# Projection and paged attention on one core: value chunks apart, the norm in ScalarE's copy, negated queries

## The chip, the cores and the metric

The kernel runs on one core of a Trainium2 chip. The metric is the device time of one execution in microseconds. Engines: TensorE (PE; PEld is its weight load), VectorE (DVE), ScalarE (ACT), GpSimd (POOL) and SyncE (SP), which here only issues transfers.

## What is computed

32 sequences of 32 tokens with 512 features. One layer projects queries (32 heads of 128), keys and values (8 heads), normalizes queries and keys by their root mean square, turns them by position (rope), attends over 512 cached positions (16 pages of 32, of which the sequence's length is valid) and the 32 fresh ones, and projects the heads back. A second step adds a product with one of 16 small matrices per sequence.

```python
q = rope(rmsnorm(x @ Wq.T, q_norm_w), pos); k = rope(rmsnorm(x @ Wk.T, k_norm_w), pos)
v = x @ Wv.T
scores = einsum('bqhd,bkhd->bhqk', q, k_all) * SCALE
scores = where(valid, scores, -1e30)
o = einsum('bhqk,bkhd->bqhd', softmax(scores), v_all)
x = x + einsum('bse,de->bsd', o, Wo)
x = x + einsum('bct,bcd->bdt', x, W[condition])
```

## The kernel before

Three blocks run one after the other, each with its own program for every engine: `project`, `attend`, `finish`. Products that need fp32 accuracy are made of three products of rounded parts (hi x hi, hi x lo, lo x hi), so each operand is split: one engine rounds it (`w_hi`, `x_hi`, `k_hi`, `q_hi`), VectorE subtracts to get the rest (`*_lo`).

**project** works in units: 12 chunks of 512 weight columns times 8 tiles of 128 tokens, 96 units, in this order: two chunks of values (units 0 to 15), two of keys (16 to 31), eight of queries (32 to 95). One unit is 12 products of 128x512 on TensorE into one of four banks QP (L377 to 379; for units 0 to 3 interleaved by quarter of the data as it lands, L357). A value unit is then copied by ScalarE (L413) to `outb` and stored by SP. A key or query unit (a "turned" one) takes: ScalarE's square (L416) and copy to `raw` (L419); VectorE's sum of squares (L546), mean (L548), product with the cosines (L551) and sum (L563, for keys L557); POOL's two products with the sines (L461) and power -1/2 (L469); for keys also VectorE's multiplication by the norm (L560). A query's norm is kept in `q_rs` and used much later, as the scale of the exponential. Two units later TensorE transposes the four heads (L388), ScalarE copies them out (L432) and SP stores them to `kq_fresh` (L340). Beside this, ScalarE and VectorE split the next chunk's weights (L441, L538), SP loads the chunk after it and, in units 16 to 31, the first two sequences' pages. VectorE computes the angle tables (L495 to 525), ScalarE their sines (L405), before the first turned unit; POOL's first value gather waits for them. Semaphores order the engines; each engine's program is strictly in the order written.

At the end SP waits until the last query chunk's first tile is stored, then loads the fresh queries, keys and values of sequences 0 and 1 back from memory (L176, L177, L184).

**attend** has 256 units (sequence, key head; four query heads of 32 tokens side by side make the 128 rows). Per unit: POOL rounds the keys (L773), VectorE takes the rest (L850), TensorE makes the scores (L684 to 686), VectorE adds the mask and takes the row maximum (L865) and multiplies it by the negated scale to get the bias (L878), ScalarE takes the exponential with that bias and scale (L739), VectorE the reciprocal of the sum, ScalarE applies it (L746), TensorE transposes (L693), ScalarE copies (L729), TensorE multiplies by the values (L710). Every fourth unit adds the fresh tokens (L698, L733, L717). At its start VectorE splits the first queries (L832, L837) and moves the scales from token to head layout (`move_scales`, L809). **finish** is the output projection and the last step (L994 to L1002).

## Time and profile before

| | |
|---|---|
| time, median of 3 runs | 1139.36 us (1137.86 to 1139.52) |
| the profiled execution | 1142.14 us |
| its span | 1140.2 us, mean granted clock 0.989 |
| busy: PE / DVE / ACT / POOL | 1099.0 / 889.4 / 726.0 / 632.7 us |
| transfers | 238.20 MB, 208 GB/s of memory traffic |

The span goes from the first to the last instruction. Busy times of overlapping instructions are not added twice, and the ends of matrix products are modelled; the distance between starts is the surer measure. The granted clock is a share of TensorE's 2.4 GHz. "idle before <- X" names what released an instruction after an idle time.

### The profile page before, as it was taken

How to read it: one execution, taken by the hardware profiler on the slowest of the kernel's cores; microseconds unless marked ns; L12 is line 12 of the kernel's file. 1: busy time of each engine (PE TensorE's matmuls, PEld its weight loads, DVE VectorE, ACT ScalarE, POOL GpSimd, SP SyncE). 2: the span in 40 equal slices, each digit the busy share in tenths (PEclk: the TensorE clock that was granted, in tenths of full speed). 3: DMA queues.
4: the chain of work that ended last, by engine and by line, in shares of the span. 5: the costliest groups of instructions: out<-in, count | busy, mean ns of one | idle time of the engine just before them, and what ended most of it. 6: DMA issues, size and time to landing. Idle time of an engine off the chain costs nothing. (4 is left out here: it accounts for less than half of the span.)

```text
span 1140.2 us, 27530 instructions
## 1 busy us (share of the span) xinstructions
PE 1099.0 (96%) x7440; PEld 999.2 (88%) x7440; DVE 889.4 (78%) x2018; ACT 726.0 (64%) x1497; POOL 632.7 (55%) x727
## 2 busy tenths in 40 slices
PE   7989999999959999999999999999999999999998
PEld 5867788888849999999999999999999998888885
DVE  6289998888878888888888888888888885455545
ACT  4344555555538999999999999999999893000000
POOL 0177999888966666666666666666666560000000
PEclk9999999999978999999999999999999999999999
DMA  6555333333265878787878787888788852653521
GB/s 235 210 175 166 121 121 120 118 116 120 81 193 193 301 262 305 262 306 268 297 264 296 257 299 264 293 276 305 261 301 270 285 184 90 175 161 110 158 63 74
DMA packets 197562, 238.20 MB, mean 209 GB/s; under 512 B 18323, under 2 KB 162195, under 8 KB 196116
## 3 DMA queue, kind: packets, MB, share of 16 engines
q1 hardware_dynamic: 177554, 170.51, 45.8%
q0 software_dynamic: 18432, 67.12, 17.0%
q10 hardware_dynamic: 1538, 0.13, 0.1%
q8 instruction: 16, 0.26, 0.1%
q14 instruction: 22, 0.18, 0.0%
HBM read 197.84 MB, written 39.85 MB: 208 GB/s over the span
## 5 line engine op out<-in xcount | busy, mean ns | idle before, releaser
L710 PE MATMUL outT<-pT,v_raw 128*128 128x128 f32 x2048 | 272.3, 276 | 5.6 <-DMA v_raw<-in_v_c,row_now 5.5
L710 PEld LDWEIGHTS outT<-pT,v_raw 128*128 128x128 f32 x2048 | 248.7, 192 | 9.8 <-DMA v_raw<-in_v_c,row_now 9.6
L739 ACT ACTIVATE prob<-score,nbias,q_scale 128x544 f32<-128x544 f32 x256 | 215.8, 843 | 57.2 <-DVE nbias L878 55.0
L865 DVE CUSTOM_DVE_ANT_0 score<-scores,mask 128x544 f32<-128x544 f32 x256 | 184.6, 721 | 69.4 <-PE scores L686 54.4
L773 POOL TENSOR_SCALAR k_hi<-k_raw 128x544 fp32r<-128x544 f32 x256 | 197.7, 781 | 40.5 <-PE scores L686 27.4
L850 DVE TENSOR_TENSOR k_lo<-k_raw,k_hi 128x544 fp32r<-128x544 f32 x256 | 198.6, 776 | 5.3 <-POOL k_hi L773 3.0
L746 ACT ACTIVATE prob<-prob,rtotal 128x512 f32<-128x512 f32 x256 | 181.6, 709 | 0.0
L684 PE MATMUL scores<-k_hi,q_hi 128*128 128x272 f32 x512 | 170.3, 333 | 9.6 <-DVE q_lo L837 4.7
L165 POOL DMA_INDIRECT v_raw<-in_v_c,row_now x128 | 148.7, 1161 | 41.8 <-issue 28.7
L461 POOL TENSOR_TENSOR o_raw<-o_raw,v_raw 128x256 f32<-128x256 f32 x160 | 142.5, 911 | 27.4 <-ACT o_raw L419 26.8
L693 PE MATMUL probsT<-ident,prob 128*128 128x128 f32 x1024 | 154.1, 273 | 0.7 <-ACT pT L729 0.4
L377 PE MATMUL QP<-w_hi,x_hi 128*128 128x512 f32 x368 | 151.6, 412 | 1.0 <-DVE w_lo L538 1.0
L729 ACT COPY pT<-probsT 128x512 f32<-128x512 f32 x256 | 146.4, 572 | 6.1 <-PE probsT L693 4.9
L686 PE MATMUL scores<-k_hi,q_lo 128*128 128x272 f32 x512 | 149.2, 291 | 0.0
L685 PE MATMUL scores<-k_lo,q_hi 128*128 128x272 f32 x512 | 148.9, 291 | 0.0
L379 PE MATMUL QP<-w_hi,x_lo 128*128 128x512 f32 x368 | 145.0, 394 | 0.0
L378 PE MATMUL QP<-w_lo,x_hi 128*128 128x512 f32 x368 | 144.2, 392 | 0.0
L416 ACT ACTIVATE o_raw<-QP 128x512 f32<-128x512 f32 x80 | 47.9, 599 | 121.5 <-PE QP L379 121.5
L693 PEld LDWEIGHTS probsT<-ident,prob 128*128 128x128 f32 x1024 | 122.0, 141 | 1.4 <-ACT prob L746 0.6
L684 PEld LDWEIGHTS scores<-k_hi,q_hi 128*128 128x128 f32 x512 | 98.6, 192 | 10.9 <-DVE q_lo L837 5.1
L685 PEld LDWEIGHTS scores<-k_lo,q_hi 128*128 128x128 f32 x512 | 98.8, 193 | 0.0
L686 PEld LDWEIGHTS scores<-k_hi,q_lo 128*128 128x128 f32 x512 | 97.7, 191 | 0.0
(106 smaller groups left out, 1933.9 us busy)
## 6 DMA issues: line engine op xcount, KB each, us to landing
k_raw<-in_kT SPq DMA_DIRECT2D x512, 128.0 KB
kq_fresh<-o_raw SPq DMA_DIRECT2D x80, 256.0 KB, 2.3
q_raw<-kq_fresh SPq DMA_DIRECT2D x32, 512.0 KB, 4.5
heads_out<-o_out SPq DMA_DIRECT2D x32, 384.0 KB, 3.8
o_raw<-heads_out SPq DMA_DIRECT2D x6, 2048.0 KB, 9.5
wo_raw<-in_w_all SPq DMA_DIRECT2D x11, 1024.0 KB, 5.5
wo_raw<-in_woT SPq DMA_DIRECT2D x8, 1024.0 KB, 11.5
v_fresh_all<-o_raw SPq DMA_DIRECT2D x16, 256.0 KB, 2.3
```

What stands on the lines that cost most here:

```text
L165: nc.gpsimd.indirect_dma_start(sh.v_raw[:, par, c, :], None, v_c, bass.IndirectOffsetOnAxis(sh.row_now[:, par, c:c + 1], 0), bounds_check= ...
L377: nc.tensor.matmul(bank[:, :], x_hi[:, k, cols], w_hi[:, slot, k, :], start=(k == 0), stop=False)
L684: nc.tensor.matmul(out, hi, k_hi[:, p4, ks], start=True, stop=False)
L685: nc.tensor.matmul(out, hi, k_lo[:, p4, ks], start=False, stop=False)
L686: mm = nc.tensor.matmul(out, lo, k_hi[:, p4, ks], start=False, stop=True)
L693: tr = nc.tensor.transpose(TPa[:, c * P:(c + 1) * P], prob[:, quad2(v), head(v), c * P:(c + 1) * P], ident[:, :])
L710: mm = nc.tensor.matmul(out, v_raw[:, par, c, hd], pT[:, w.slot(2), c * P:(c + 1) * P], start=(head(w) == 0 and c == 0), stop=False, skip_ ...
L739: nc.scalar.activation(prob[:, quad2(u), head(u), :], score[:, u.slot(2), :], ACT.Exp, bias=nbias[:, u.slot(NS):u.slot(NS) + 1], scale=q_s ...
L746: nc.scalar.activation(part, part, ACT.Copy, scale=rtotal[:, quad2(x), head(x):head(x) + 1]).then_inc(pn_done, 1)
L773: nc.gpsimd.tensor_scalar(k_hi[:, p4, :].rearrange("p (n c) -> p n c", c=PSIZE), k_raw[:, par, :, h * PSIZE:(h + 1) * PSIZE], 1.0, 1.0, AL ...
L850: nc.vector.tensor_tensor(k_lo[:, p4, :].rearrange("p (n c) -> p n c", c=PSIZE), k_raw[:, par, :, h * PSIZE:(h + 1) * PSIZE], k_hi[:, p4, ...
L865: nc.vector.tensor_tensor_reduce(score[:, v.slot(2), :].rearrange("p (a c) -> p a c", a=2), SP_[v.slot(2)][:, :, 0:HALF], mask[:, :].rearr ...
```

## The change

- Order of chunks: values 0, keys, queries, values 1. The turned units are now 8 to 87; units 88 to 95 are the second value chunk. Values go to memory through buffers of their own (`v_out`) with semaphores of their own.
- The norm: the power moves ahead of the copy, and ScalarE's copy to `raw` becomes four copies of one head each with the norm as scale, one step later. POOL's and VectorE's rope products follow one step later, the sum two. The separate multiplication for keys is gone, `q_rs` too.
- The query weights of the norm are negated and the constants placed so that scores come out negated and scaled. VectorE takes the minimum, which is the exponential's bias as it is; the scale is the constant -1. `move_scales` and the bias product are gone.
- Transposes are made for two units at every second step, four and five units later.
- `hi_area` and `lo_area` are shared by the weights' even buffers in `project` and keys and first queries in `attend`. Behind the turned units `project` rounds and splits the first queries and the keys of attention's first three units (`READY`). Fresh queries and keys of sequences 0 and 1 are loaded at step 89, fresh values at 92.
- Start: weight quarters first, the tokens in two halves; nine small loads are issued by ScalarE; four fp32 products on zeros run first (`WARM`); the last group of interleaved products is x_lo, not w_lo.
- The row numbers for the mask (`key`) are loaded at the start of `attend`, and SP waits for all stores there before it loads output weights. `finish` uses `k_raw` for its token tiles.

```diff
+NS = 4
+READY = 3
+TURN_BACK = 5
+WARM = 4
...
+        self.hi_area = sb("hi_area", [P, NS * KEYS + QUAD * P], F32R)
...
+        self.k_hi = self.hi_area[:, 0:NS * KEYS].rearrange("p (n k) -> p n k", n=NS)
...
+        self.q_hi = self.hi_area[:, NS * KEYS:]
...
+        rs = sb("rs", [P, 2, 4])
         minus_half = sb("minus_half", [P, 4])
+        v_out = [sh.q_raw.rearrange("p a (b n) -> p (a b) n", n=NC_), sh.wo_raw[:, 0, :, :]]
+        warm = sh.v_raw[:, 1, VCH - 1, 0:NC_]
...
+            if u.n() < V0 or u.n() >= NU - TILES:
+                return "v"
+            return "k" if u.n() < V0 + KU else "q"
         def turned(u):
-            return u.n(-KU)
+            return u.n(-V0)
...
+                v = u.back(TURN_BACK)
+                if v.within(NU) and kind(v) != "v":
+                    o, tile = v.slot(4), v.j % TILES
+                    wait(sp, t_evac, turned(v) + 1)
+                    col = (v.base // TILES + (v.j // TILES - 1)) * P
                     dst = kq_f[tile * BT:(tile + 1) * BT, :, bass.ds(col, P)].rearrange("b d c -> d b c")
-                    src = outb[:, o, :].rearrange("p (b c) -> p b c", b=BT)
-                sp.dma_start(dst, src).then_inc(out_sent[o], 16)
-                if v.static() and v.n() == NU - TILES + 3:
-                    sp.wait_ge(out_sent[0], 16 * ((NU - TILES) // 4 + 1))
+                    sp.dma_start(dst, outb[:, o, :].rearrange("p (b c) -> p b c", b=BT)).then_inc(out_sent[o], 16)
+                if u.within(NU) and kind(u) == "v":
+                    o, tile = u.slot(4), u.j % TILES
+                    chunk, n = v_tile(u)
+                    wait(sp, v_evac, n + 1)
+                    sp.dma_start(v_f[tile * P:(tile + 1) * P, chunk * NC_:(chunk + 1) * NC_], v_out[chunk][:, o, :]).then_inc(v_sent[o], 16)
+                if u.static() and u.n() == NU - TILES - 1 + 2:
+                    for o in range(4):
+                        sp.wait_ge(v_sent[o], 16 * TILES // 4)
+                    sp.wait_ge(out_sent[0], 16 * ((NU - 3 * TILES) // 4 + 1))
+                    for b in range(2):
+                        load_fresh(nc, sh, kq_f, b, b)
...
+            pe.wait_ge(warm_set, 1)
+            for i in range(WARM):
+                nc.tensor.matmul(TP[0][:, :], warm[:, 0:P], warm[:, :], start=True, stop=True)
...
+                if u.slot(2) == 0:
+                    return
+                for v in (u.back(TURN_BACK), u.back(TURN_BACK - 1)):
+                    if not v.within(NU) or kind(v) == "v":
+                        continue
+                    if v.static() and v.n() == V0:
                         pe.wait_ge(ident_in, 16)
                     wait(pe, rp_done, turned(v) + 1)
-                    wait(pe, t_evac, v.n(-3))
-                    for h in range(4):
-                        tr = nc.tensor.transpose(TP[v.slot(4)][:, h * P:(h + 1) * P], rp[:, v.slot(4), h * D:(h + 1) * D], ident[:, :])
+                    wait(pe, t_evac, turned(v) - 3)
+                    rows = rp[:, v.slot(4), :]
+                    for r in range(4):
+                        tr = nc.tensor.transpose(TP[v.slot(4)][:, r * P:(r + 1) * P], rows[:, r * P:(r + 1) * P], ident[:, :])
                     tr.then_inc(t_done, 1)
...
+            for bl in range(BT):
+                src = seq_tile[bl * TILES:(bl + 1) * TILES].partition_broadcast(S)
+                act.dma_start(pos_i[bl * S:(bl + 1) * S, :], src).then_inc(small_in, 16)
...
+                act.wait_ge(w0_in[k], 16)
+                nc.scalar.copy(w_hi[0][:, k, :], w_raw[:, 0, k, :]).then_inc(w0_hi_done, 1)
                 act.wait_ge(x_in[k], 16)
-                nc.scalar.copy(x_hi[:, k, :], x_raw[:, k, :]).then_inc(x_hi_done, 1)
-                act.wait_ge(w0_in[k], 16)
-                nc.scalar.copy(w_hi[:, 0, k, :], w_raw[:, 0, k, :]).then_inc(w0_hi_done, 1)
+                nc.scalar.copy(x_hi[:, k, halves[0]], x_raw[:, k, halves[0]]).then_inc(x_hi_done, 1)
...
+                if u.within(NU) and kind(u) != "v":
                     wait(act, mm_done, u.n(1))
...
-                        wait(act, ss_done, turned(u) - 1)
-                        nc.scalar.activation(sq[:, u.slot(2), :], bank[:, :], ACT.Square).then_inc(sq_done, 1)
-                        wait(act, m1_done, turned(u) - 1)
-                        wait(act, m2_done, turned(u) - 1)
-                        nc.scalar.copy(raw[:, u.slot(2), :], bank[:, :]).then_inc(qp_read, 1)
...
+                    wait(act, ss_done, turned(u) - 1)
+                    nc.scalar.activation(sq[:, u.slot(2), :], QP[u.slot(4)][:, :], ACT.Square).then_inc(sq_done, 1)
+                w = u.back(1)
+                if w.within(NU) and kind(w) != "v":
+                    wait(act, rs_done, turned(w) + 1)
+                    wait(act, m1_done, turned(w) - 1)
+                    wait(act, m2_done, turned(w) - 1)
+                    for r in range(4):
+                        cols = slice(r * D, (r + 1) * D)
+                        last = nc.scalar.activation(raw[:, w.slot(2), cols], QP[w.slot(4)][:, cols], ACT.Copy, scale=rs[:, w.slot(2), r:r + 1])
+                    last.then_inc(qp_read, 1)
+                if u.within(NU) and kind(u) == "v":
+                    o = u.slot(4)
+                    chunk, n = v_tile(u)
+                    wait(act, mm_done, u.n(1))
+                    wait(act, v_sent[o], n // 4 * 16 if n // 4 % 2 else 0)
+                    if chunk and n == TILES:
+                        act.wait_ge(w_split, CHUNKS - 2)
+                    nc.scalar.copy(v_out[chunk][:, o, :], QP[o][:, :]).then_inc(qp_read, 1)
+                    act.wait_ge(qp_read, u.n(1))
+                    act.sem_inc(v_evac, 1)
...
+                if kind(u) != "v":
+                    n, p2 = turned(u), u.slot(2)
+                    wait(pool, ms_done, n + 1)
+                    wait(pool, qp_read, u.n(-1))
+                    nc.gpsimd.tensor_tensor(rs[:, p2, :], ms[:, p2, :], minus_half[:, :], ALU.pow).then_inc(rs_done, 1)
+                w = u.back(1)
+                if w.within(NU) and kind(w) != "v":
+                    n, p2, qk, tile = turned(w), w.slot(2), int(kind(w) == "k"), w.j % TILES
+                    wait(pool, qp_read, w.n(1))
+                    wait(pool, rp_done, n - 1)
...
+            pool.wait_ge(sh.k_in[0], 16 * PLACES)
+            pool.wait_ge(mm_done, NU - TILES)
+            for h in range(READY):
+                nc.gpsimd.tensor_scalar(sh.k_hi[:, h, :].rearrange("p (n c) -> p n c", c=PSIZE), sh.k_raw[:, 0, :, h * PSIZE:(h + 1) * PSIZE],
+                                        1.0, 1.0, ALU.mult, ALU.mult).then_inc(sh.khi_done, 1)
...
+            nc.vector.tensor_scalar(wb[:, 0, :], wb[:, 0, :], -1.0, None, ALU.mult).then_inc(wb_set, 1)
+            nc.vector.tensor_scalar(wb[:, 1, :], wb[:, 1, :], float(np.sqrt(D)), None, ALU.mult).then_inc(wb_set, 1)
...
+                if kind(u) != "v":
+                    n = turned(u)
+                    wait(dve, sq_done, n + 1)
+                    wait(dve, rs_done, n - 1)
+                    nc.vector.reduce_sum(ss[:, p2, :], heads4(sq[:, p2, :]), AX.X).then_inc(ss_done, 1)
+                    wait(dve, ss_done, n + 1)
+                    nc.vector.tensor_scalar(ms[:, p2, :], ss[:, p2, :], D * EPS, None, ALU.add).then_inc(ms_done, 1)
+                w = u.back(1)
+                if w.within(NU) and kind(w) != "v":
+                    n, qk, p2, tile = turned(w), int(kind(w) == "k"), w.slot(2), w.j % TILES
+                    wait(dve, qp_read, w.n(1))
+                    wait(dve, rp_done, n - 1)
+                    nc.vector.tensor_tensor(heads4(m1[:, p2, :]), heads4(raw[:, p2, :]),
+                                            rope_c[:, qk, tile:tile + 1, :].to_broadcast([P, 4, D]), ALU.mult).then_inc(m1_done, 1)
+                w = u.back(2)
+                if w.within(NU) and kind(w) != "v":
+                    n, p2 = turned(w), w.slot(2)
+                    wait(dve, m2_done, n + 1)
+                    wait(dve, m1_done, n + 1)
+                    wait(dve, t_done, n - 3)
+                    nc.vector.tensor_tensor(rp[:, w.slot(4), :], m1[:, p2, :], m2[:, p2, :], ALU.add).then_inc(rp_done, 1)
...
+            dve.wait_ge(sh.q_in[0], 16)
+            dve.wait_ge(mm_done, NU - TILES)
+            nc.vector.tensor_copy(sh.q_hi, sh.q_raw[:, 0, 0:QUAD * P]).then_inc(sh.qhi_done, 1)
+            dve.wait_ge(sh.qhi_done, 1)
+            nc.vector.tensor_tensor(sh.q_lo, sh.q_raw[:, 0, 0:QUAD * P], sh.q_hi.bitcast(F32), ALU.subtract).then_inc(sh.qlo_done, 1)
+            for h in range(READY):
+                dve.wait_ge(sh.khi_done, h + 1)
+                nc.vector.tensor_tensor(sh.k_lo[:, h, :].rearrange("p (n c) -> p n c", c=PSIZE), sh.k_raw[:, 0, :, h * PSIZE:(h + 1) * PSIZE],
+                                        sh.k_hi[:, h, :].bitcast(F32).rearrange("p (n c) -> p n c", c=PSIZE), ALU.subtract).then_inc(sh.klo_done, 1)
...
+            sp.dma_start(key[:, :], iota.partition_broadcast(P)).then_inc(sh.key_in, 16)
+            for o in range(4):
+                sp.wait_ge(sh.v_sent[o], V_STORES)
+                sp.wait_ge(sh.kq_sent[o], KQ_STORES)
...
-                                         bias=nbias[:, u.slot(NS):u.slot(NS) + 1], scale=q_scale[:, bass.ds(u.n(), 1)],
+                                         bias=low_s[:, u.slot(NS):u.slot(NS) + 1], scale=-1.0,
...
-                for bl in range(BT):
-                    for r in range(R):
-                        last = nc.vector.tensor_scalar(qs[r * S:(r + 1) * S, :, bl, :], qr[bl * S:(bl + 1) * S, :, :, r], SCALE, None, ALU.mult)
...
+                                                   mask[:, :].rearrange("p (a c) -> p a c", a=2), 1.0, 3e38, ALU.add, ALU.min,
+                                                   accum_out=low_s[:, p4:p4 + 1]).then_inc(low_done, 1)
...
-                    nc.vector.tensor_tensor(nbias[:, p4:p4 + 1], top_s[:, p4:p4 + 1], sh.q_nscale[:, bass.ds(v.n(), 1)], ALU.mult).then_inc(bias_done, 1)
...
-    w_all = np.concatenate([a["L0_cond_Wv"], a["L0_cond_Wk"], a["L0_cond_Wq"]], axis=0)
+    w_v = a["L0_cond_Wv"]
+    w_all = np.concatenate([w_v[:NC_], a["L0_cond_Wk"], a["L0_cond_Wq"], w_v[NC_:]], axis=0)
```

## Rows read from the trace of the kernel before

**Rows 1.** Stages: length, busy of PE, PEld, DVE, ACT, POOL, then PEclk, DMA share, GB/s.

```profile
60.00:128.00 68.00, 58.33 (x268) 44.46 (x267) 61.93 (x91) 31.44 (x59) 54.03 (x52) 0.97 0.52 153
128.00:324.40 196.40, 196.11 (x983) 161.81 (x982) 171.78 (x276) 110.16 (x212) 178.54 (x185) 1.00 0.37 117
324.40:345.40 21.00, 8.62 (x33) 6.76 (x33) 17.08 (x45) 5.77 (x11) 9.34 (x13) 0.57 0.58 187
345.40:945.00 599.60, 593.98 (x5096) 589.62 (x5097) 510.49 (x1415) 548.92 (x1168) 381.17 (x466) 1.00 0.80 273
```

**Rows 2.** Timeline of the start: us, duration, engine, line, tiles, count [idle before].

```profile
5.74 2.06 SPq L287 DMA_DIRECT2D pos_i<-in_seq_tile  x4
...
7.92 2.04 PE L357 MATMUL QP<-w_hi,x_hi 128*128 128x512 f32 x4 [7.92 <-ACT w_hi L400]
...
13.18 1.21 PE L357 MATMUL QP<-w_hi,x_hi 128*128 128x512 f32 x4
...
21.64 0.50 PE L377 MATMUL QP<-w_hi,x_hi 128*128 128x512 f32 x1
...
39.16 1.24 POOL L165 DMA_INDIRECT v_raw<-in_v_c,row_now  x1 [13.13 <-DVE v_raw L525]
```

**Rows 3.** Timeline of TensorE: transposes of units 16, 32 and 93.

```profile
62.88 0.63 PE L388 MATMUL TP<-ident,o_raw 128*128 128x128 f32 x4
...
128.28 0.60 PE L388 MATMUL TP<-ident,o_raw 128*128 128x128 f32 x4
...
323.48 0.60 PE L388 MATMUL TP<-ident,o_raw 128*128 128x128 f32 x4
```

**Rows 4.** Groups by line: busy us, mean ns | idle before and its releasers.

```profile
L878 DVE TENSOR_TENSOR nbias<-top_s,q_nscale 128x1 f32<-128x1 f32 x256 | 61.5, 240 | 12.8
...
L419 ACT COPY o_raw<-QP 128x512 f32<-128x512 f32 x80 | 46.5, 581 | 0.0
...
L563 DVE TENSOR_TENSOR o_raw<-o_raw 128x512 f32<-128x512 f32 x64 | 44.3, 693 | 23.1 <-POOL o_raw L461 19.9 <-DVE o_raw L551 0.4
...
L560 DVE TENSOR_TENSOR o_raw<-o_raw,k_rs 128x512 f32<-128x512 f32 x16 | 18.4, 1150 | 3.0 <-POOL k_rs L469 3.0
...
L733 ACT COPY pT_fresh<-freshT 128x128 f32<-128x128 f32 x64 | 16.7, 262 | 0.0
...
L809 DVE TENSOR_SCALAR q_scale<-q_rs 32x64 f32<-32x64 f32 x16 | 4.1, 258 | 0.2
```

**Rows 5.** Timeline of VectorE and POOL, a key unit and a query unit.

```profile
101.10 1.39 POOL L469 TENSOR_TENSOR k_rs<-ms,minus_half 128x4 f32<-128x4 f32 x1 [1.43 <-DVE ms L548]
...
102.46 1.86 POOL L461 TENSOR_TENSOR o_raw<-o_raw,v_raw 128x256 f32<-128x256 f32 x2
...
102.59 1.14 DVE L560 TENSOR_TENSOR o_raw<-o_raw,k_rs 128x512 f32<-128x512 f32 x1 [0.19 <-POOL k_rs L469]
...
209.71 1.95 POOL L461 TENSOR_TENSOR o_raw<-o_raw,v_raw 128x256 f32<-128x256 f32 x2 [0.28 <-ACT o_raw L419]
```

**Rows 6.** Timeline from the projection to attention.

```profile
324.36 0.66 PE L388 MATMUL TP<-ident,o_raw 128*128 128x128 f32 x4 [0.29 <-DVE o_raw L563]
...
330.09 1.28 ACT L739 ACT_TABLE_LOAD   x1 [0.81 <-PEq L195]
...
340.28 0.72 DVE L865 CUSTOM_DVE_ANT_0 score<-scores,mask 128x544 f32<-128x544 f32 x1 [0.23 <-DVE mask L860]
...
345.36 1.12 PE L693 MATMUL probsT<-ident,prob 128*128 128x128 f32 x4 [0.31 <-ACT prob L746]
```

**Rows 7.** Timeline of TensorE in attention and at the end.

```profile
608.12 0.60 PE L693 MATMUL probsT<-ident,prob 128*128 128x128 f32 x4
608.56 0.27 PE L698 MATMUL freshT<-ident,prob_fresh 128*128 128x128 f32 x1
...
1128.66 8.31 PE L1002 MATMUL Y<-x_sb,blocks 128*128 128x512 f32 x16
```

**Rows 8.** DMA issues of the page: count, KB each, median us to landing.

```profile
kq_fresh<-o_raw SPq DMA_DIRECT2D x80, 256.0 KB, 2.3
```

273 lines of the change are left out of this document (103 added, 170 removed).

## The prediction

> **What bounds the kernel now.** I read the view by stages first [rows 1]. From 128 to 324.4 us (the query chunks of the projection) TensorE is busy 196.1 of 196.4 us, and from 345.4 to 945 us (attention) 594.0 of 599.6. In both no other engine can set the time. The reader should look for the two stretches in which this is not so: 60 to 128 us, TensorE 58.3 of 68.0 with VectorE at 61.9, and 324.4 to 345.4 us, 8.6 of 21.0 with a granted clock of 0.57. These are the key chunks and the step from projection to attention. A third place is the start: the first product waits until 7.92 us for the rounded weight [rows 2].
>
> Then the timeline of TensorE, with the transposes as a ruler [rows 3]: those of unit 16 (the first key unit) begin at 62.88, of unit 32 at 128.28, of unit 93 at 323.48. A key unit takes 65.40 / 16 = 4.09 us, a query unit 195.20 / 61 = 3.20 us. The value units 4 to 18, without transposes, take (62.88 - 21.64) / 15 = 2.75 us [rows 2, 3]. So twelve products cost 2.75 us, four transposes 0.45 more, and a key unit loses another 0.89 us. The groups by line name the loser [rows 4]: VectorE multiplies each key tile by its norm (L560, 1.15 us x16), and TensorE's transposes wait for it. I use the distances of the rows here, not the busy times, which overlap.
>
> **The change, part by part.** The sum is made against the profiled span of 1140.2 us. That execution took 1142.14 us, the median of the three runs is 1139.36; I subtract the same microseconds from the median.
>
> *Start.* The weight's quarters come first and x in halves, nine small loads move from SP's queue to ScalarE's, and four fp32 products on zeros run before the data. Four loads of positions take 2.06 us of issue on SP [rows 2], 0.52 each, so nine keep ScalarE's queue until about 0.7 + 4.6 = 5.3 us. Two casts of some 0.6 us each then release the first product: 6.6 us, later if the table load comes behind the issues. The four warming products are eight instructions, as the eight of L1002 are sixteen, of at most 8.31 / 16 = 0.52 us [rows 7]. At half the clock they take up to 8.3 us from about 1 us. The first real product thus starts between 6.6 and 9.3 us; I take 7.8. Before, the first twelve went at 1.2 GHz: 7.92 to 13.18 us [rows 2], 0.44 each, against 2.75 / 12 = 0.23 later. If the warming has raised the clock, 48 products take 11.0 us and unit 4 starts at 18.8, not 21.64: 2.8 us gained, bounds 1.3 and 4.0. A clock that zeros don't raise gives 2.5 back. SP loses the nine issues, which nothing on its path waited for.
>
> *Key units.* The multiplication by the norm moves into ScalarE's copy: one 128x512 copy (L419, 0.58 us) becomes four of 128x128 [rows 4]. The nearest row is L733, a 128x128 copy at 0.26 us [rows 4]; four are 1.05 us, or 2.1 if a scale read from memory doubles each. ScalarE is busy 110.2 us in the 61.4 query units of the second row [rows 1], 1.79 per unit, and would come to 2.3 to 3.3. I take 2.4: nearly all of a copy's time is its data and those are the same bytes. Since 2.4 is under 3.20 it costs nothing; the four banks of QP give the chain three units of room. VectorE sheds 1.15 us and an addition step, so a key unit has the query unit's work and 3.20 us: 16 x 0.89 = 14.2 us gained. One piece is given back. The turned units now begin at unit 8, about 29.8 us, and the tables, which waited for nobody before, must be ready. VectorE's chain for them ended with the release of the first gather at 39.16 [rows 2]; it shifts with the earlier splits and by two steps to about 34. Then four gathers of 1.24 us or a little more stand ahead of unit 8's power on POOL, until about 39.5. After the power and four scaled copies unit 12, which needs that bank, starts near 42.5 instead of 18.8 + 8 x 2.75 = 40.8. That costs 1.7 us (0 to 4). Net 12.5.
>
> *Order of the step.* The power is now ahead of POOL's rope products, and the addition follows two units later. The same instructions remain in a query unit, in which POOL is busy 178.5 / 61.4 = 2.91 of 3.20 us and VectorE 2.80 [rows 1]. So the unit stays at 3.20 if their mutual hindrance does not grow. It exists: L560 stands at 1.14 us beside a POOL product that had begun just before, where the sum of two tiles takes 0.69 [rows 4], and the power takes 1.39 beside VectorE's work [rows 5]. POOL waited 0.28 us per unit [rows 5], which is all its slack. The longest pair of products and the longest power together are 1.95 + 1.39 = 3.34 us [rows 5]. Cost 0, bound 80 x 0.14 = 11 us. The Trainium skill, GPSIMD Engine Reference, section "Key points", says that GpSimd shares its SBUF interfaces with VectorE and contends with VectorE instructions that have two SBUF inputs; by that rule POOL's unit could pass 3.20 us and the sum would be up to 11 us higher, and the trace shows such hindrance only without a loss so far.
>
> *Transposes in pairs.* Forty changes of mode fall away. Four transposes cost 0.44 us in attention, until the next transpose starts [rows 7], and 0.45 in the projection. That leaves next to nothing for a change, yet the first product after them seems slow. I take 1 us in all, bounds 0 and 3.
>
> *Second value chunk last.* Its eight units, 22 us of products without VectorE or POOL, now cover the drain of the query units, the trip of the fresh queries and keys through memory, the first splits (L832, L837, three each of L773 and L850). Before, all of that lay between the last product, 324.36, and the transposes of attention unit 0 at 345.36: 21.0 us, of which the moves of the scales (L809, 16 x 0.26) fell away altogether [rows 4, 6]. What is late next: with the last product at X, the value copy (0.6), its store's issue (0.4) and the block's end bring attention to X + 1.6 (0.8 us from the copy's end to the next engine before [rows 6]). Scores 0 and 1 run at once. The row numbers for the mask, however, are now loaded there: queued behind the value stores, 2.3 us to landing as other 256 KB transfers have [rows 8], so X + 4.1; mask 0.5, first masked score X + 4.7. From the masked score to the transposes it was 345.36 - 340.28 = 5.1 us [rows 6]; without the bias product and the second score's wait about 4.3. Transposes at X + 9.0 (7.5 to 12). Since the transposes of units 94 and 95 are now inside the loop, 0.9 us come off: 21.0 - 9.0 - 0.9 = 11.1 us gained. SP's queue holds the 2 MB of output weights until all stores have landed; nobody needs them until the end.
>
> *Attention.* The bias product goes (L878, 0.24 us x256 [rows 4]). TensorE has no wait for it, so this is worth 0, bound 2 us; its remaining 5.6 us of idle time [rows 1] belong mostly to gathers. The slow clock at 345.36, seen in transposes of 1.12 us for four where 0.60 is usual [rows 6, 7], may end earlier: 0.5 us.
>
> **Sum:** 2.8 + 12.5 + 1.0 + 11.1 + 0.5 = 27.9 us. The span becomes 1112.3 us and the median 1139.36 - 27.9 = 1111.5.
>
> **Rivals.** (1) *The shared path of VectorE and POOL binds.* For: POOL has 0.28 us of slack, and VectorE's multiplication, addition and split now stand back to back, which keeps the power waiting. Against: the same operations fitted before with tighter waits. At 3.34 us per turned unit, 11.2 us: 1122.7. (2) *The cover of the boundary is thinner:* the row numbers land late, or TensorE is at half its clock for the first units. 5 us: 1116.5. (3) *VectorE's relief counts in attention,* since scores come earlier and the gathers are released earlier: 4 us, 1107.5. Against: TensorE's units follow each other without a gap. (4) *Slower than before.* One mechanism: on POOL, in every turned unit, the two products and the power must let one more VectorE instruction of 0.69 us pass: 1.95 + 1.39 + 0.69 = 4.03 us [rows 4, 5], 80 x 0.83 = 66 us lost, less the 28 gained: 1177. It decides from 3.55 us per unit, where 80 x 0.35 eats the 28 us. The rows speak against it, as even the 1.95 and the 1.39 came from different units.
>
> **How the numbers follow.** Forecast 0.56, (1) 0.18, (2) 0.13, (3) 0.09, (4) 0.03, and 0.01 that the gains are hidden elsewhere. The forecast's own range from its bounds is 1107 to 1116. With (1) to (3) in it the range is 1104 to 1123, which leaves out (4) and the ends of the others. A difference of 0.2%, 2.3 us, is about what a measurement of this kernel can tell. Faster 0.96, same 0.01, slower 0.03.
>
> **What would show it.** Unit 4 starting at 18 to 19 us and TensorE starts 0.23 us apart from the first real product. Key and query units both 3.20 us apart (6.4 for two, with the paired transposes); 6.7 would be rival (1), with POOL's waits gone. One pause near unit 12. The last product at 308 to 309 us, the first attention transposes 9 us later, and the mask preceded by a wait for its row numbers. Attention and the output product the same length as before. Wrong would be any stretch in which ScalarE's scaled copies release TensorE.

## The result, and the profile after

The changed kernel takes 1122.43 us (median of 4 runs, 1121.83 to 1125.21) against 1139.44 us (4 runs, 1137.86 to 1140.67) for the kernel before: ratio 0.9857, 95% interval 0.9839 to 0.9874. The gain is 17.0 us where 27.9 were forecast. The time lies 11 us above the forecast. It is above the 1107 to 1116 us of the forecast itself, and inside the wider range only by the end that the rivals added, 1123. The profiled execution took 1125.21 us, its span is 1123.1 us.

First the view by stages, which answers to [rows 1]: length, busy of PE, PEld, DVE, ACT, POOL, then the granted clock, the share of the transfers and GB/s. The stretches are 50 steady microseconds around the key units, query units from one pair of transposes to another, last product to first transposes of attention, attention.

```profile
30.00:80.00 50.00, 48.39 (x232) 39.83 (x231) 40.36 (x69) 31.98 (x88) 42.80 (x43) 1.00 0.55 174
125.33:284.50 159.17, 159.17 (x802) 133.35 (x800) 135.01 (x227) 119.02 (x326) 146.48 (x151) 1.00 0.37 116
308.80:318.90 10.10, 4.61 (x26) 3.85 (x25) 5.64 (x16) 4.31 (x8) 3.22 (x5) 0.89 0.79 271
318.90:937.30 618.40, 605.29 (x5161) 598.17 (x5160) 497.30 (x1170) 539.65 (x1179) 397.56 (x468) 1.00 0.79 266
```

And the last stretch, cut the same way, in the kernel before:

```profile
345.40:954.50 609.10, 601.62 (x5161) 596.90 (x5161) 514.03 (x1424) 554.35 (x1179) 381.66 (x468) 1.00 0.79 269
```

The last row and its fellow of before hold nearly the whole miss, 9.8 of 10.8 us of the span. VectorE runs 254 instructions fewer in attention and is busy 16.7 us less, yet the stage is 9.3 us longer and POOL is busy 15.9 us more. In detail, with the starts on TensorE's timeline as the ruler:

| stage | before | after | gained | forecast |
|---|---|---|---|---|
| to unit 4 | 21.64 | 19.43 | 2.2 | 2.8 |
| unit 4 to the line | 302.7 | 289.4 | 13.3 | 12.5 + 1.0 - 0.9 = 12.6 |
| the line to first attention transposes | 21.0 | 10.1 | 10.9 | 11.1 + 0.9 = 12.0 |
| attention, to the first output product | 609.1 | 618.4 | -9.3 | 0.5 |
| output projection to the end | 185.7 | 185.7 | 0.0 | 0 |
| span | 1140.2 | 1123.1 | 17.1 | 27.9 |

(The line is the start of the last product in the changed kernel, 308.81. For the kernel before it is 324.36, as in the prediction, which calls this the last product; [rows 6] have the transposes of unit 94 there, and the last product starts at 323.25. The 0.9 us are the transposes of the last two query units, which the change moved ahead of the line.)

TensorE's timeline at the start, at unit 12, at two pairs of transposes 25 pairs apart, and at the step to attention, answering to [rows 2, 3, 6]:

```profile
1.45 5.98 PE L373 MATMUL TP<-v_raw 128*128 128x512 f32 x8 [1.45 <-DVE v_raw L535]
8.22 1.15 PE L377 MATMUL QP<-hi_area,x_hi 128*128 128x512 f32 x4 [0.79 <-ACT x_hi L434]
...
19.43 0.47 PE L399 MATMUL QP<-hi_area,x_hi 128*128 128x512 f32 x1
...
42.55 0.50 PE L399 MATMUL QP<-w_hi_odd,x_hi 128*128 128x512 f32 x1 [1.11 <-ACT o_raw L455]
...
125.33 1.04 PE L414 MATMUL TP<-ident,o_raw 128*128 128x128 f32 x8
...
284.50 1.04 PE L414 MATMUL TP<-ident,o_raw 128*128 128x128 f32 x8
...
313.94 0.49 DVE L906 TENSOR_SCALAR mask<-key,seq_f 128x512 f32<-128x512 f32 x1 [2.23 <-DMA key<-in_iota]
314.65 0.73 DVE L911 CUSTOM_DVE_ANT_0 score<-scores,mask 128x544 f32<-128x544 f32 x1 [0.23 <-DVE mask L906]
315.53 0.36 PE L746 MATMUL scores<-hi_area 128*128 128x272 f32 x1 [2.92 <-DVE low_s L911]
318.91 1.05 PE L755 MATMUL probsT<-ident,prob 128*128 128x128 f32 x4
```

The first real products come 0.23 us apart at once; unit 12 makes the one pause; a turned unit takes (284.50 - 125.33) / 50 = 3.18 us; the mask waits for its row numbers.

Where attention got slower is in the groups by line. First the kernel before, then the changed one (busy us, mean ns | idle before and its releasers):

```profile
L850 DVE TENSOR_TENSOR k_lo<-k_raw,k_hi 128x544 fp32r<-128x544 f32 x256 | 198.6, 776 | 5.3 <-POOL k_hi L773 3.0 <-issue 1.6
L165 POOL DMA_INDIRECT v_raw<-in_v_c,row_now x128 | 148.7, 1161 | 41.8 <-issue 28.7 <-DVE v_raw L525 13.1
L710 PEld LDWEIGHTS outT<-pT,v_raw 128*128 128x128 f32 x2048 | 248.7, 192 | 9.8 <-DMA v_raw<-in_v_c,row_now 9.6
```
```profile
L896 DVE TENSOR_TENSOR lo_area<-k_raw,hi_area 128x544 fp32r<-128x544 f32 x253 | 243.1, 961 | 9.8 <-POOL hi_area L835 9.8
L175 POOL DMA_INDIRECT v_raw<-in_v_c,row_now x128 | 177.5, 1387 | 37.7 <-issue 27.2 <-DVE v_raw L579 7.8 <-DVE lo_area L896 2.6
L772 PEld LDWEIGHTS outT<-pT,v_raw 128*128 128x128 f32 x2048 | 249.5, 192 | 14.8 <-DMA v_raw<-in_v_c,row_now 14.5
```

The gathers alone, from the same two traces (duration in ns: least/median/most, then first and last start):

```profile
L165 POOL DMA_INDIRECT v_raw<-in_v_c,row_now x128: 1007/1113/1637, 39.2 to 931.7; - x128
```
```profile
L175 POOL DMA_INDIRECT v_raw<-in_v_c,row_now x128: 1000/1363/1667, 35.0 to 914.8; - x128
```

Three numbers rise together, although none of these instructions was changed. VectorE's subtraction of the keys (`k_lo`) goes from 776 to 961 ns, POOL's gather of the values from 1161 to 1387 ns, and TensorE's wait for gathered values from 9.6 to 14.5 us. Single events of VectorE and POOL show how, again before, then after:

```profile
606.20 1.11 POOL L773 TENSOR_SCALAR k_hi<-k_raw 128x544 fp32r<-128x544 f32 x1
607.48 1.12 POOL L165 DMA_INDIRECT v_raw<-in_v_c,row_now  x1 [0.17 <-issue]
607.58 0.16 DVE L878 TENSOR_TENSOR nbias<-top_s,q_nscale 128x1 f32<-128x1 f32 x1
607.70 0.73 DVE L850 TENSOR_TENSOR k_lo<-k_raw,k_hi 128x544 fp32r<-128x544 f32 x1
```
```profile
566.81 0.70 DVE L896 TENSOR_TENSOR lo_area<-k_raw,hi_area 128x544 fp32r<-128x544 f32 x1
566.85 1.65 POOL L175 DMA_INDIRECT v_raw<-in_v_c,row_now  x1 [0.17 <-issue]
...
573.68 1.10 POOL L175 DMA_INDIRECT v_raw<-in_v_c,row_now  x1 [0.27 <-issue]
574.64 2.39 DVE L896 TENSOR_TENSOR lo_area<-k_raw,hi_area 128x544 fp32r<-128x544 f32 x1
574.82 0.41 POOL L852 TENSOR_TENSOR prob_fresh<-prob,rtotal 128x128 f32<-128x128 f32 x1
575.19 1.26 POOL L835 TENSOR_SCALAR hi_area<-k_raw 128x544 fp32r<-128x544 f32 x2
```

Before, the gather begins at 607.48, the small bias product stands in front of `k_lo`, and `k_lo` begins 0.22 us behind the gather: 1.12 and 0.73 us, neither of them stretched. After, `k_lo` begins 0.04 us ahead of the gather, and the gather takes 1.65 us. In the other event `k_lo` begins at 574.64 while POOL runs four instructions almost without a gap, until 576.45; it takes 2.39 us and ends 0.58 us behind the last of them. The theory for the experiments: the bias product of 0.24 us, which cost TensorE nothing, held `k_lo` back so that it and the gather seldom met in the bad order. The whole traces bear this out: of the 128 gathers, 18 begin while `k_lo` runs in the kernel before and 66 in the changed one, and the last gather of a sequence takes 1.12 us in the mean before and 1.63 after.

### The profile page after: what moved, and what is told of

It is laid out like the page before. It is cut to its first block and busy times, and to the rows that moved or that the text cites. A ratio compares the mean times of both kernels' runs of the same rounds, so it can differ in the third digit from the quotient of the medians.

```text
span 1123.1 us, 27025 instructions
## 1 busy us (share of the span) xinstructions
PE 1097.1 (98%) x7448; PEld 1000.3 (89%) x7448; DVE 843.0 (75%) x1736; ACT 757.0 (67%) x1741; POOL 646.5 (58%) x727
## 5 line engine op out<-in xcount | busy, mean ns | idle before, releaser
L772 PEld LDWEIGHTS outT<-pT,v_raw 128*128 128x128 f32 x2048 | 249.5, 192 | 14.8 <-DMA v_raw<-in_v_c,row_now 14.5
L896 DVE TENSOR_TENSOR lo_area<-k_raw,hi_area 128x544 fp32r<-128x544 f32 x253 | 243.1, 961 | 9.8 <-POOL hi_area L835 9.8
L835 POOL TENSOR_SCALAR hi_area<-k_raw 128x544 fp32r<-128x544 f32 x253 | 190.4, 759 | 47.5 <-PE scores L748 27.4
L801 ACT ACTIVATE prob<-score,low_s 128x544 f32<-128x544 f32 x256 | 192.9, 753 | 21.9 <-DVE low_s L911 18.3
L175 POOL DMA_INDIRECT v_raw<-in_v_c,row_now x128 | 177.5, 1387 | 37.7 <-issue 27.2
L498 POOL TENSOR_TENSOR rs<-ms,minus_half 128x4 f32<-128x4 f32 x80 | 103.2, 1290 | 16.2 <-DVE ms L601 10.2
L455 ACT ACTIVATE o_raw<-QP,rs 128x128 f32<-128x128 f32 x320 | 91.2, 373 | 16.2 <-POOL rs L498 15.9
L746 PE MATMUL scores<-hi_area 128*128 128x272 f32 x256 | 84.4, 330 | 5.5 <-DVE low_s L911 2.9
L746 PE MATMUL scores<-hi_area,q_hi_odd 128*128 128x272 f32 x256 | 84.8, 331 | 0.0
L399 PE MATMUL QP<-w_hi_odd,x_hi 128*128 128x512 f32 x192 | 76.9, 401 | 1.1 <-ACT o_raw L455 1.1
L401 PE MATMUL QP<-w_hi_odd,x_lo 128*128 128x512 f32 x192 | 75.2, 392 | 0.0
L400 PE MATMUL QP<-w_lo_odd,x_hi 128*128 128x512 f32 x192 | 74.7, 389 | 0.0
```

What stands on the lines that cost most here:

```text
L175: nc.gpsimd.indirect_dma_start(sh.v_raw[:, par, c, :], None, v_c, bass.IndirectOffsetOnAxis(sh.row_now[:, par, c:c + 1], 0), bounds_check= ...
L498: nc.gpsimd.tensor_tensor(rs[:, p2, :], ms[:, p2, :], minus_half[:, :], ALU.pow).then_inc(rs_done, 1)
L746: nc.tensor.matmul(out, hi, k_hi[:, p4, ks], start=True, stop=False)
L772: mm = nc.tensor.matmul(out, v_raw[:, par, c, hd], pT[:, w.slot(2), c * P:(c + 1) * P], start=(head(w) == 0 and c == 0), stop=False, skip_ ...
L801: nc.scalar.activation(prob[:, quad2(u), head(u), :], score[:, u.slot(2), :], ACT.Exp, bias=low_s[:, u.slot(NS):u.slot(NS) + 1], scale=-1. ...
L835: nc.gpsimd.tensor_scalar(k_hi[:, p4, :].rearrange("p (n c) -> p n c", c=PSIZE), k_raw[:, par, :, h * PSIZE:(h + 1) * PSIZE], 1.0, 1.0, AL ...
```

## The experiments

The kernel before ran again on the chip of each group of runs: 1140.48 us with the first four, 1139.62 with the second four, 1140.35 with the third. Ratios are to it. Attention is measured by the stage length as in the table above, and on TensorE's timeline the distances beyond the usual one, summed over the stage without its ends: from a unit's transposes to its value products (the wait for gathered values) and from a unit's scores to the next transposes.

**The bias product back, and out of the kernel before.** Run a1_bias adds to the changed kernel, behind the reciprocal:

```diff
+                if v.within(UNITS):
+                    p4 = v.slot(NS)
+                    wait(dve, low_done, v.n(1))
+                    nc.vector.tensor_tensor(bias_s[:, p4:p4 + 1], low_s[:, p4:p4 + 1], ones[:, p4:p4 + 1], ALU.mult).then_inc(bias_done, 1)
```

and lets the exponential wait for it and use it. What was expected:

> The changed kernel with a bias product of 128x1 put back on VectorE at its old place (times a tile of ones, so nothing else changes). Theory A (attention grew because VectorE, relieved of the product, now stands beside POOL's last gather of each sequence, whose descriptors take 1.65 us instead of 1.12): the last gather is back at 1.12 us, TensorE's waits for gathered values fall by some 5 us, attention from its first transposes to the output product takes about 609 us instead of 618, and the time is 6 to 9 us below the changed kernel's 1122.4. Theory B (another cause: the shared buffers' places, the order of the loads): attention stays at 618 us and the time at 1122 to 1124.

Measured: 1115.82 us (1111.85 to 1117.32), ratio 0.9775 (0.9745 to 0.9805). More work, 6.6 us faster than the changed kernel. Attention 610.0 us, `k_lo` 789 ns in the mean, gathers 1117 ns in the median, not 1363.

Run b1_nobias takes lines 875 to 878 (the product `nbias`) out of the kernel before; its exponential runs with a bias of zero. What was expected:

> The kernel before without the bias product; the exponential takes a constant zero as bias, so probabilities are scaled differently, but it waits for the row maximum as before. Theory A: attention grows from 609 to about 618 us, the last gather of a sequence goes from 1.12 to 1.65 us, and the time is 6 to 9 us above the kernel before. Theory B: attention stays at 609 us or gains up to 2 us. My prediction's own view was 0 to 2 us gained.

Measured: 1148.66 us (1148.35 to 1149.75), ratio 1.0078 (1.0053 to 1.0102). Less work, 8.2 us slower than before. Attention 616.8 us, `k_lo` 972 ns, gathers 1336 ns. So removing the product, with its wait for the maximum or minimum, costs 6.6 us in the one kernel and 8.2 in the other.

**The instruction or its effect on ScalarE.** With the product the exponential also comes later. Run a7_bias_unused keeps only the four lines above; the exponential neither waits for the result nor reads it. What was expected:

> The changed kernel with the 128x1 product back on VectorE, at the old place, but nothing reads its result and the exponential does not wait for it. It tells apart what the product does in attention. If it is VectorE's own order (the product keeps the two-input subtraction k_lo from starting ahead of the gather), attention is back at 610 us as in the run where the exponential used the product, gathers at about 1.12 us, time 1115 to 1117 us. If it was the later exponential, attention stays at 617 to 619 us, the gather at 1.36 us or more, time 1122 us.

Measured: 1114.92 us (1112.05 to 1116.91), ratio 0.9783 (0.9756 to 0.981). Attention 605.2 us, gathers 1117 ns, `k_lo` 782 ns. An instruction whose result nobody reads gives back all of it, so the later exponential is not needed for the effect.

**Its place.** Run a9_behind_split moves such a product behind `k_lo`:

```diff
+                if u.within(UNITS):
+                    p4 = u.slot(NS)
+                    nc.vector.tensor_tensor(bias_s[:, p4:p4 + 1], ones[:, p4:p4 + 1], ones[:, p4:p4 + 1], ALU.mult).then_inc(bias_done, 1)
                 v = u.back(2)
```

What was expected:

> The changed kernel with an unused 128x1 product on VectorE again, but directly behind the subtraction k_lo of each unit instead of ahead of the next one. If what counts is that something short stands ahead of k_lo, so that the gather starts first, this place does not help: gathers at 1.36 us median or more, attention 617 to 619 us, time 1122 us. If any additional 0.2 us on VectorE will do, since the whole order slips by it, attention comes back to 605 to 610 us, time 1115 us.

Measured: 1122.35 us (1121.32 to 1122.6), ratio 0.9835 (0.9813 to 0.9857). The time is that of the kernel without a product, so 0.2 us added anywhere do not help. Yet more than the place differs: this product reads only `ones` and has no `wait(dve, low_done, ...)` in front, which the one of a7_bias_unused has. Which of the two keeps `k_lo` back, the product or its wait, was not tried apart. And the gathers did not do what was expected: their median is 1117 ns. The loss took the other way, through `k_lo`:

```profile
572.71 1.10 POOL L175 DMA_INDIRECT v_raw<-in_v_c,row_now  x1 [0.27 <-issue]
573.07 0.67 DVE L891 TENSOR_TENSOR lo_area<-q_raw,hi_area 128x512 fp32r<-128x512 f32 x1
573.65 2.40 DVE L900 TENSOR_TENSOR lo_area<-k_raw,hi_area 128x544 fp32r<-128x544 f32 x1
573.84 0.41 POOL L855 TENSOR_TENSOR prob_fresh<-prob,rtotal 128x128 f32<-128x128 f32 x1
574.21 1.26 POOL L838 TENSOR_SCALAR hi_area<-k_raw 128x544 fp32r<-128x544 f32 x2
```

The same step of a7_bias_unused, with the small product ahead:

```profile
586.16 1.10 POOL L175 DMA_INDIRECT v_raw<-in_v_c,row_now  x1 [0.27 <-issue]
586.56 0.16 DVE L928 TENSOR_TENSOR bias_s<-low_s,ones 128x1 f32<-128x1 f32 x1
586.66 0.69 DVE L891 TENSOR_TENSOR lo_area<-q_raw,hi_area 128x512 fp32r<-128x512 f32 x1
587.27 1.02 DVE L900 TENSOR_TENSOR lo_area<-k_raw,hi_area 128x544 fp32r<-128x544 f32 x1
587.30 0.41 POOL L855 TENSOR_TENSOR prob_fresh<-prob,rtotal 128x128 f32<-128x128 f32 x1
```

In the first, `k_lo` starts 0.16 us before the gather ends and itself ends behind the three POOL instructions that follow: 2.40 us. In the second it starts 0.01 us after the gather's end and 0.03 us ahead of the next POOL instruction, and takes 1.02. Some 0.17 us in the order of starts goes with 1.4 us in the duration. There are thus two losses, and the runs share them out differently (the waits in us over the stage; `k_lo` over 1.5 us counted in the timeline from 400 to 900 us, some 210 each):

| kernel | small product | attention | wait for values | scores to transposes | `k_lo` mean ns, over 1.5 us | gather median ns |
|---|---|---|---|---|---|---|
| before | ahead | 609.1 | 8.6 | 0.1 | 776, 0 | 1113 |
| b1_nobias | none | 616.8 | 9.5 | 6.7 | 972, 27 | 1336 |
| after | none | 618.4 | 13.3 | 3.3 | 961, 27 | 1363 |
| a1_bias | ahead | 610.0 | 8.1 | 0.0 | 789, 0 | 1117 |
| a7_bias_unused | ahead | 605.2 | 5.4 | 0.0 | 782, 0 | 1117 |
| a9_behind_split | behind | 615.6 | 6.2 | 8.1 | 983, 30 | 1117 |
| a2_gather1345 | none | 599.1 | 0.0 | 0.0 | 921, 0 | 1129 |
| a3_gather1235 | none | 598.6 | 0.0 | 0.6 | 865, 1 | 1384 |

Two things in the whole traces tie the columns together. A gather that begins while `k_lo` runs takes 1.11 us plus what `k_lo` has left, less 0.12 us; all 66 of the changed kernel fit this within 0.05 us. And in the changed kernel and b1_nobias every wait of over 0.1 us between scores and transposes comes within 6 us behind a `k_lo` of over 1.5 us. The last gather of a sequence takes 1.63 us in the mean in b1_nobias and 1.11 in a1_bias, a7_bias_unused and a9_behind_split.

**Earlier gathers.** The values of a sequence are gathered in four parts, at units 1, 3, 5 and 6 of the eight of the sequence before; the last lands when they are needed. Run a3_gather1235:

```diff
-GATHER_AT = (1, 3, 5, 6)
+GATHER_AT = (1, 2, 3, 5)
```

What was expected:

> The changed kernel with POOL's second, third and fourth gather of each sequence one step earlier (after heads 2, 3 and 5 instead of 3, 5 and 6). If the last gather's landing sets the start of each sequence's value products: it lands about 2 us earlier, TensorE's wait for values vanishes (13 us in attention), and the time falls to 1109 to 1113. If the landing is set by the page loads that share the queues, the gain is under 3 us. If POOL's earlier gathers delay the rounding of keys, the gain is given back there.

Measured: 1105.38 us (1103.15 to 1106.12), ratio 0.969 (0.9664 to 0.9716). TensorE no longer waits for values at all, though the gathers are as long as in the changed kernel. The gain is 17.1 us and not the 9 to 13 expected: only one `k_lo` takes over 1.5 us with the new order, and the waits behind the scores go too, from 3.3 to 0.6 us.

Run b2_gather1235 makes the same edit in the kernel before. What was expected:

> The same move of the gathers in the kernel before. There the wait for values is 8.5 us in attention: 1131 to 1134 us if the landing sets it. The difference between this run and the changed kernel with early gathers is then the change without its side effect: by the prediction's sum 28 us, minus what else went wrong.

Measured: 1136.5 us (1135.62 to 1138.34), ratio 0.9968 (0.9957 to 0.9979). That is 4.0 us below the kernel before; 6 to 9 were expected. The waits for values are gone here too, but 5.9 us have come between scores and transposes, with no `k_lo` over 1.5 us; their cause was not looked for. With the gathers early in both kernels the change is worth 1136.5 - 1105.4 = 31.1 us. Attention is 604.6 us here and 598.6 in a3_gather1235: once landings are covered, attention of the changed kernel is the faster one.

Run a2_gather1345 moves only the last two gathers, by one unit (`GATHER_AT = (1, 3, 4, 5)`). What was expected:

> The changed kernel with the third and the fourth gather of a sequence one unit (2.3 us) earlier, the second where it was. If only the landing of the last gather holds the value products of the next sequence, and by 0.5 to 1 us, then 2.3 us are enough: no waits of TensorE for v_raw, attention 599 us, time 1105 us as with all three moved. If landing takes longer than that, or the moved gather slows the scores instead, attention is 605 us or more, time 1110 us or more.

Measured: 1105.14 us (1104.04 to 1105.31), ratio 0.9684 (0.9662 to 0.9706), attention 599.1 us. One unit is enough.

**The key units' multiplication.** Run b3_nokeynorm is the kernel before without L560 and its waits for the addition and the power; its keys stay without the norm:

```diff
-                if qk:
-                    nc.vector.tensor_tensor(m1[:, p2, :], m1[:, p2, :], m2[:, p2, :], ALU.add).then_inc(add_done, 1)
-                    wait(dve, add_done, n + 1)
-                    wait(dve, rs_done, n + 1)
-                    nc.vector.tensor_tensor(heads4(rp[:, u.slot(4), :]), heads4(m1[:, p2, :]),
-                                            k_rs[:, p2, :].unsqueeze(2).to_broadcast([P, 4, D]), ALU.mult).then_inc(rp_done, 1)
-                else:
-                    nc.vector.tensor_tensor(rp[:, u.slot(4), :], m1[:, p2, :], m2[:, p2, :], ALU.add).then_inc(rp_done, 1)
+                nc.vector.tensor_tensor(rp[:, u.slot(4), :], m1[:, p2, :], m2[:, p2, :], ALU.add).then_inc(rp_done, 1)
```

What was expected:

> The kernel before without the multiplication of the key tiles by their norm (the keys stay without a norm). If that multiplication is the whole of the key units' loss, as the prediction has it, transposes of units 16 to 32 come 3.20 us apart instead of 4.09 and the time falls by 14.2 us, to 1126. If VectorE is bound by the rest of the key unit as well (the weight splits, the angle tables), they come 3.5 us apart or more and the time falls by 10 us or less.

Measured: 1125.42 us (1124.4 to 1126.57), 14.2 us below the kernel before, ratio 0.9867 (0.984 to 0.9894). The first key units' transposes on TensorE's timeline:

```profile
62.52 0.60 PE L388 MATMUL TP<-ident,o_raw 128*128 128x128 f32 x4
65.73 0.60 PE L388 MATMUL TP<-ident,o_raw 128*128 128x128 f32 x4
68.92 0.60 PE L388 MATMUL TP<-ident,o_raw 128*128 128x128 f32 x4
```

3.20 us apart instead of 4.09: one instruction, with its waits, was the whole of it.

**The start and the pairs.** Run a4_nowarm sets `WARM = 0`. What was expected:

> The changed kernel without the four fp32 products on zeros. If these raise the granted clock before the data arrives, the first real products take 0.44 us each again for about 5 us and unit 4 starts 2.5 us later, at 22 us; time 1125 us. If the clock rises with the first real products whatever went before, unit 4 stays at 19.4 us and the time at 1122.4. The first real product is at 8.2 us in either case, since it waits for the cast of x.

Measured: 1124.38 us (1122.44 to 1125.1), ratio 0.9856 (0.9829 to 0.9884), no different from the changed kernel by the ratio. The timeline is sharper:

```profile
7.91 2.05 PE L377 MATMUL QP<-hi_area,x_hi 128*128 128x512 f32 x4 [7.91 <-ACT x_hi L434]
9.76 1.86 PE L377 MATMUL QP<-lo_area,x_hi 128*128 128x512 f32 x4
11.45 1.08 PE L377 MATMUL QP<-hi_area,x_lo 128*128 128x512 f32 x4
...
20.78 0.47 PE L399 MATMUL QP<-hi_area,x_hi 128*128 128x512 f32 x1
```

The first eight products come 0.44 us apart, at half the clock (1.2 GHz), the later ones 0.23 (the distances tell it; the granted clock of the views reads 1.00 for both stretches), and unit 4 comes at 20.78 instead of 19.43. The warming is worth 1.35 us, not the 2.5 expected. The first real product came 0.3 us earlier than in the changed kernel, in both released by ScalarE's cast of x.

Run a5_single transposes one unit in every step instead of two in every second:

```diff
-                if u.slot(2) == 0:
-                    return
-                for v in (u.back(TURN_BACK), u.back(TURN_BACK - 1)):
+                for v in (u.back(TURN_BACK - 1),):
```

What was expected:

> The changed kernel with the four transposes of one unit at every step, instead of eight for two units at every second step. The prediction puts the pairing at 1 us in all, 0 to 3: turned units 3.19 to 3.22 us apart instead of 3.18, time 1122.4 to 1125. A rival: single transposes come when rope's sum for their unit is only just ready, so TensorE waits for VectorE and the units take 3.25 us or more, 1128 us.

Measured: 1124.43 us (1123.22 to 1125.66), ratio 0.9857 (0.9831 to 0.9883); transposes from 126.56 to 286.56 us for 50 units, 3.20 us each against 3.18, with no wait for rope's sum. Over 80 units 1.3 us.

**The step to attention.** Run a8_late_splits sets `READY = 0` (which takes the early key splits away), takes the early query split out of the projection and makes it at attention's first unit. What was expected:

> The changed kernel without the splits of the first queries and keys at the end of the projection; they are made at the start of attention, as in the kernel before. The prediction gives the boundary 11.1 us for everything that the last value chunk covers. Four roundings and four subtractions (1.2 us for the queries, then 0.65 and 0.69 us for each key tile, the first two of which count) would come back in the open: the first attention transposes 2.5 to 3.5 us later, time 1125 to 1126 us. If the wait for the row numbers hides them, 1122.4 to 1123.5 us.

Measured: 1124.91 us (1122.59 to 1126.07), ratio 0.986 (0.9833 to 0.9886). First transposes 12.4 us after the last product instead of 10.1, a little under the 2.5 to 3.5 expected, since the wait for the row numbers ran beside the splits.

Run a6_key_gather has the early gathers of a3_gather1235 and loads `key` in the projection:

```diff
+            sp.dma_start(sh.key[:, :], iota.partition_broadcast(P)).then_inc(sh.key_in, 16)
```

What was expected:

> The changed kernel with the gathers at units 1, 2, 3, 5 and the row numbers for the mask loaded inside the projection. The mask waited 2.23 us for them at the start of attention, and the third score behind it 2.92 us. If their landing alone sets that wait, the first attention transposes come 7.9 us after the last product instead of 10.1, and the time is 1103 us. If the next thing is as late (the exponential's table load, the slow clock of the first units), they come after 9.5 us or more, and the time stays at 1105 us.

Measured: 1103.24 us (1101.43 to 1103.99), ratio 0.9673 (0.9651 to 0.9695), the fastest kernel here. The first transposes come 8.0 us after the last product, and the mask no longer waits. TensorE's granted clock did not fall at the step either (four transposes there take 0.66 us, in a3_gather1235 1.05), so the 2.1 us below a3_gather1235 hold both. The mask and the score behind it:

```profile
309.81 0.47 DVE L907 TENSOR_SCALAR mask<-key,seq_f 128x512 f32<-128x512 f32 x1
310.51 0.72 DVE L912 CUSTOM_DVE_ANT_0 score<-scores,mask 128x544 f32<-128x544 f32 x1 [0.23 <-DVE mask L907]
```

## Why the prediction was wrong, and where it was right

The sum missed by 10.9 us, and attention has nearly all of it. That the time is within 0.3 us of the 1122.7 of rival (1) is chance: that rival did not come about.

*Start.* First product 8.22 us for 7.8 (the small loads and the table load kept ScalarE until 6.9 us, "later if the table load comes behind the issues"), unit 4 at 19.43 for 18.8. That the warming raises the clock held; its share is 1.35 us, not 2.5. The other 0.86 is there without the warming: in a4_nowarm, whose first product starts when it did before, eight products ran at 1.2 GHz and not twelve [rows 2]. Why was not tried.

*Key units.* 0.89 us each was right, and b3_nokeynorm shows the multiplication with its waits as the cause. The pause at unit 12 ended at 42.55 us, forecast near 42.5; TensorE's idle time there is 1.11 us for the 1.7 of the sum. The fit of 42.55 is luck: unit 4 came 0.6 us late, and the pause was 0.6 us short. ScalarE's scaled copies took 0.37 us each, more than the 0.26 of L733. It was busy 119.0 / 50 = 2.38 us per unit, forecast 2.4.

*Order of the step.* Rival (1) did not come about. The power, which stands for the hindrance, went from 1.17 us in the mean of the query units before to 1.29 in the mean of all units, but it cost nothing: POOL was busy 146.5 / 50 = 2.93 us per unit, as before (2.91), and TensorE 159.17 of 159.17.

*Transposes in pairs.* 1 us forecast, 1.3 from a5_single's distances.

*Second value chunk.* 10.9 us by the prediction's line, for 12.0. The 21.0 us before were counted from 324.36, and the last product stands 1.1 us ahead of that:

```profile
323.25 0.39 PE L379 MATMUL QP<-w_hi,x_lo 128*128 128x512 f32 x1
```

Counted from there the step took 22.1 us, and moving it to the forecast 9.0 would have been worth 13.1; 12.0 came. Of its parts, the row numbers were the late transfer as named (mask 2.2 us late), worth 2.1 us in a6_key_gather together with the clock; the early splits are worth 2.3 us. The first transposes came 10.1 us after the last product's start for 9.0, since the third score waited for `low_s` and the granted clock was half again (0.50 from 317.4 to 321.5 us, 1.05 us for four transposes at 318.91).

*Attention: the step that failed.* It said of the bias product: "TensorE has no wait for it, so this is worth 0, bound 2 us". It was worth between -6.6 and -8.2 us, by the times of a1_bias, a7_bias_unused and b1_nobias. The profiled stage lost 9.3, of which TensorE's two waits of the table make 16.6 - 8.7 = 7.9. The 0.5 us for the slow clock did not come either: after the first transposes of attention the granted clock stayed at 0.50 until 323.5, 4.6 us, and before until 347.9, 2.5 us, which makes a loss of about 1 us (an estimate: half of the 2.1 us more). Rival (3) looked at the same instruction with the wrong sign. The premise was true, TensorE did not wait for the product; the conclusion left out what stands behind it on VectorE. That was `k_lo`, with two SBUF inputs, and on POOL a gather. Their starts are within 0.2 us of each other for 13 of the 128 gathers before and for 70 after. The prediction priced the "mutual hindrance" of VectorE and POOL in the projection, at up to 11 us, and did not ask for it in attention, where the same two engines meet. The trace of before shows that order matters there: 18 of its gathers take over 1.3 us (median 1113 ns, 1637 at most), and they are the 18 that begin while `k_lo` runs. At 607.70 `k_lo` is 0.22 us behind a gather, and the product of 0.24 us ahead of it was the margin. The bound could have been worked out from them: the last of a sequence's four gathers is on the path, and at 1.64 - 1.11 = 0.53 us each, 32 of them make 17 us. (An upper bound: the wait for values grew by 4.7 us.)

The Trainium skill, SBUF — State Buffer, section "SBUF: two separate sides", says that the pair of ports shared by VectorE and GpSimd is an exclusive lock: of a VectorE operation with two SBUF inputs and a GpSimd operation that reads SBUF, the one that starts first keeps it for its whole length. The rows at 566.81 agree: `k_lo` is first, and the gather is longer by about what was left of it, 1.65 us for 1.11. Two others do not. At 607.70 `k_lo` begins inside a gather and takes 0.73 us, as long as alone; in the kernel before 75 of them begin so with nothing else starting on POOL, and none takes over 0.73. And at 574.64 `k_lo` begins 0.18 us ahead of `prob_fresh` and 0.55 ahead of `hi_area`, yet it ends behind them all. There the measurement decides: what stretches `k_lo` goes with the POOL instructions behind the gather, not with the gather. The runs show the order and its price; that a lock is the cause is not shown.

What stays open: why the loss falls on the gathers in one kernel and on `k_lo` in another (a9_behind_split against the changed kernel) follows from tenths of a microsecond in a loop of two sequences, and no run was made to steer it. Attention of a7_bias_unused at 605.2 us against 610.0 of a1_bias is no finding: the profiled executions took 1112.05 and 1117.32 us, while the medians, 1114.92 and 1115.82, hardly differ.

## What to carry to other kernels

An instruction that nobody waits for still keeps the next one on its engine from starting. Before taking one away, look at what is behind it, and whether that shares anything with an instruction of another engine that begins within the time saved. And cover a transfer that lands just in time first: one line that moved the last two gathers by one unit took 17 us off the changed kernel, and with the gathers early in both kernels the change was worth 31 us, not 17. It covered the long gathers; the long `k_lo` all but vanished with it, and why was not tried.

## What the runs showed of the hardware

- Taking 256 instructions of 0.24 us, with their waits, from VectorE made the kernel before 8.2 us slower; putting as many, whose result nobody reads, into the changed one made it 7.5 us faster.
- A gather of values mostly holds POOL for 1.10 to 1.13 us. Where a subtraction of VectorE with two inputs began just before it, it takes up to 1.67 us: longer by what the subtraction has left, less 0.12 us. The other way round nothing happens: a subtraction that begins inside a gather, with nothing else starting on POOL, takes its usual 0.72 us (75 cases in the kernel before).
- The same subtraction took 2.39 and 2.40 us where it began 0.14 to 0.16 us before a gather's end and POOL had three instructions right behind the gather: they began later and all ended ahead of it.
- Products on zeros raise TensorE's clock for the real ones: with eight such instructions from 1.45 to 7.43 us in front, the first twelve real products came 0.23 us apart; without them the first eight came 0.44 apart.
